# Router products with both weight parts in one stationary, and ranks in five products a chunk

### What is the reference?

```python
x = x + tanh(g_xattn[0]) * xattn(layernorm(x), ctx_2048, Wq, Wk, Wv)   # 32 heads of 16, 361 keys a batch
h = layernorm(x)                                                       # 1600 x 512
router_logits = h @ router_w.T                                         # 1600 x 8
topk_vals, topk_ids = top_k(router_logits, 1)
xs = h * sigmoid(topk_vals)
for e in range(8):
    routed += where(topk_ids == e, silu_mul(xs @ w_gate_up[e]) @ w_down[e], 0)   # hidden width 1024
x = x + tanh(g_ffn[0]) * (routed + silu_mul(h @ shared_gate_up) @ shared_down)
```

### What was edited?

The high and low parts of the router's weights stand next to each other in one tensor, and each product of the logits takes both as one stationary of 16 columns. For each 128 rows of the contraction there are two products (activation high, activation low) in place of three, so 8 a chunk part and not 12; the result has 16 rows, also holds the low by low term, and is copied and turned back as 16 rows. VectorE takes the logits with a reduction that adds the two halves, in place of a copy. The ranks of the four batches of a chunk stand side by side in 32 columns: one product with the triangular matrix, three with ones on ever fewer columns, and one that broadcasts the running count, 5 in all in place of 14.

```diff
@@ -266,7 +266,7 @@
 def lay_out_routing(k, sb):
     N, E = k.N, k.E
     k.w_router_raw = sb("w_router_raw", [P, k.KD, E], F32)
-    k.wrT = [sb(f"w_router_{p}", [P, k.KD, E], F32R) for p in ("hi", "lo")]
+    k.wrT = sb("w_router_split", [P, k.KD, 2, E], F32R)
     k.logits = sb("logits", [N, CT, E], F32)
     k.top = sb("top", [N, CT, E], F32)
     k.top_index = sb("top_index", [N, CT, E], U32)
...
@@ -1172,9 +1173,10 @@
     wait_route_bank(k, w, c, CT)
     for chunk, columns, place in token_parts(k, k.CW * c, k.CW * c + k.CW):
         for i in range(k.KD):
-            for n, (a, x) in enumerate(PAIR):
-                made = PE.matmul(bank[0:k.E, place], k.wrT[a][:, i, :], turned_part(k, c, chunk, x)[:, i, columns],
-                                 start=(i == 0 and n == 0), stop=(i == k.KD - 1 and n == 2))
+            both = k.wrT[:, i].rearrange("p s e -> p (s e)")
+            for x in range(2):
+                made = PE.matmul(bank[0:2 * k.E, place], both, turned_part(k, c, chunk, x)[:, i, columns],
+                                 start=(i == 0 and x == 0), stop=(i == k.KD - 1 and x == 1))
     made.then_inc(k.logits_made, 1)
 
 
...
@@ -1182,9 +1184,10 @@
     bank = route_bank(k, c, CT + 1)
     w.wait_ge(k.logits_copied, c + 1)
     wait_route_bank(k, w, c, CT + 1)
+    E2 = 2 * k.E
     for i in range(CT):
-        turned = PE.transpose(bank[0:k.N, k.E * i:k.E * i + k.E], k.logitsT[:, k.N * i:k.N * i + k.N],
-                              k.ident32[0:k.E, 0:k.E])
+        turned = PE.transpose(bank[0:k.N, E2 * i:E2 * i + E2], k.logitsT[:, k.N * i:k.N * i + k.N],
+                              k.ident32[0:E2, 0:E2])
     turned.then_inc(k.logits_turned, 1)
 
 
...
@@ -1193,13 +1196,12 @@
     w.wait_ge(k.moe_constants, k.n_moe_constants)
     w.wait_ge(k.rt_small, ROUTE_V * c + 13)
     wait_route_bank(k, w, c, CT + 2)
-    for i in range(CT):
-        terms = [(k.before, k.onehot[:, i, :])] + [(k.ones16, k.onehot[:, m, :]) for m in range(i)]
-        terms.append((k.ones16, k.counted[:, c % 2, :]))
-        for n, (a, x) in enumerate(terms):
-            ranked = PE.matmul(bank[0:k.N, k.E * i:k.E * i + k.E], a[:], x, start=(n == 0),
-                               stop=(n == len(terms) - 1))
-    ranked.then_inc(k.ranked, 1)
+    places = bank[0:k.N, 0:CT * k.E].rearrange("n (j e) -> n j e", j=CT)
+    PE.matmul(places, k.before[:], k.onehot[:], start=True, stop=False)
+    for m in range(1, CT):
+        PE.matmul(places[:, m:CT, :], k.ones16[:], k.onehot[:, 0:CT - m, :], start=False, stop=False)
+    counted = k.counted[:, c % 2, :].unsqueeze(1).to_broadcast([k.N, CT, k.E])
+    PE.matmul(places, k.ones16[:], counted, start=False, stop=True).then_inc(k.ranked, 1)
 
 
 def pe_route(k, PE, w, c, step):
...
@@ -1226,7 +1228,7 @@
 def act_route_logits(k, A, w, c):
     w.wait_ge(k.logits_made, c + 1)
     w.wait_ge(k.logits_turned, c)
-    A.activation(k.logitsT, route_bank(k, c, CT)[0:k.E, 0:k.CW], ACT.Copy).then_inc(k.logits_copied, 1)
+    A.activation(k.logitsT, route_bank(k, c, CT)[0:2 * k.E, 0:k.CW], ACT.Copy).then_inc(k.logits_copied, 1)
 
 
 def act_route_gate(k, A, w, c):
...
@@ -1267,8 +1269,8 @@
 def dve_route_top(k, V, w, c):
     before = ROUTE_V * c
     w.wait_ge(k.logits_turned, c + 1)
-    V.tensor_copy(k.logits[:], route_bank(k, c, CT + 1)[0:k.N, 0:CT * k.E]
-                  .rearrange("n (j e) -> n j e", j=CT)).then_inc(k.rt_small, 1)
+    halves = route_bank(k, c, CT + 1)[0:k.N, 0:2 * CT * k.E].rearrange("n (j s e) -> n j e s", j=CT, s=2)
+    V.tensor_reduce(k.logits[:], halves, AX.X, ADD).then_inc(k.rt_small, 1)
     w.wait_ge(k.rt_small, before + 1)
     for i in range(CT):
         V.max(k.top[:, i, :], k.logits[:, i, :]).then_inc(k.rt_small, 1)
```

More of the change, by code:

```diff
@@ L242, in late @@
         return sb(name, shape, dt)
-    k.logitsT = k.rows[0][0:k.E, 0:k.CW]
+    k.logitsT = k.rows[0][0:2 * k.E, 0:k.CW]
     k.none_fill = k.rows[0].bitcast(I32)[:, 0:k.E * k.CAP // P]
@@ L668, in act_attention @@
             w.wait_ge(k.router_in, 16)
-            A.activation(k.wrT[0][:], k.w_router_raw[:], ACT.Copy).then_inc(k.router_high, 1)
+            A.activation(k.wrT[:, :, 0, :], k.w_router_raw[:], ACT.Copy).then_inc(k.router_high, 1)
         for c, o in route_offsets(s):
@@ L851, in dve_attention @@
             w.wait_ge(k.router_high, 1)
-            V.tensor_tensor(k.wrT[1][:], k.w_router_raw[:], k.wrT[0][:].bitcast(F32), SUB).then_inc(k.router_low, 1)
+            V.tensor_tensor(k.wrT[:, :, 1, :], k.w_router_raw[:], k.wrT[:, :, 0, :].bitcast(F32),
+                            SUB).then_inc(k.router_low, 1)
         for c, o in route_offsets(s):
```

### Where does the old version spend its time?

One profiled execution on the slowest core, in us unless ns is written; L12 is line 12 of the kernel. 1 busy time (PEld: TensorE's weight loads), 2 busy tenths in 40 slices (PEclk: granted clock), 3 DMA queues, 4 the chain that ended last, 5 costly groups with the idle time before them and its releaser, 6 DMA issues. The chain is left out here.

```text
span 971.6 us, 24830 instructions
## 1 busy us (share of the span) xinstructions
PE 945.1 (97%) x10541; PEld 783.8 (81%) x10541; DVE 625.5 (64%) x1450; ACT 548.7 (56%) x839; POOL 173.9 (18%) x206
## 2 busy tenths in 40 slices
PE   5999999999999999999889999999999999999997
PEld 4777767777777777777777998999988988988886
DVE  6887655856558655676566444344577777777774
ACT  4677676677676677676632121221356666666653
POOL 1002121121113122113242300000111123112211
PEclk9999999999999999999999999999999999999999
DMA  8454634655445655356462311011387787788762
GB/s 315 103 117 91 110 85 91 142 95 107 88 104 133 146 89 117 76 101 139 100 139 97 90 31 36 23 44 56 125 253 216 236 239 231 215 235 240 225 208 63
DMA packets 175403, 129.98 MB, mean 134 GB/s; under 512 B 114610, under 2 KB 152498, under 8 KB 175288
## 3 DMA queue, kind: packets, MB, share of 16 engines
q1 hardware_dynamic: 165864, 108.60, 45.2%
q0 software_dynamic: 6544, 16.46, 5.5%
q10 hardware_dynamic: 2880, 3.29, 1.0%
HBM read 88.79 MB, written 13.56 MB: 105 GB/s over the span
## 5 line engine op out<-in xcount | busy, mean ns | idle before, releaser
L585 PE MATMUL bank<-arena_f32r 128*128 128x512 f32 (+1 forms) x1308 | 331.2, 403 | 13.0 <-DVE arena_f32r L948 11.4
L585 PEld LDWEIGHTS bank<-arena_f32r 128*128 128x128 f32 (+1 forms) x1308 | 231.9, 183 | 75.4 <-DVE arena_f32r L900 10.6
L779 ACT ACTIVATE probs<-score_banks 128x1600 f32<-128x1600 f32 x96 | 144.9, 1509 | 46.6 <-PE score_banks L604 46.1
L1691 ACT ACTIVATE hT_hi<-arena_f 128x224 fp32r<-128x224 f32 (+2 forms) x96 | 42.2, 441 | 117.4 <-DVE arena_f L1702 117.4
L1630 PE MATMUL bank<-xnT,arena_f32r 128*128 128x224 f32 (+1 forms) x720 | 103.5, 295 | 0.0
L1630 PEld LDWEIGHTS bank<-xnT,arena_f32r 128*128 128x128 f32 x720 | 97.8, 192 | 1.9 <-issue 0.8
L1702 DVE TENSOR_TENSOR arena_f<-bank,arena_f 128x224 f32<-128x224 f32 (+2 forms) x93 | 41.2, 443 | 65.8 <-PE bank L1630 65.3
L619 PEld LDWEIGHTS bank<-probs,values 128*17 128x17 f32 (+1 forms) x3072 | 63.6, 97 | 23.4 <-issue 21.5
L619 PE MATMUL bank<-probs,values 128*17 128x100 f32 (+1 forms) x3072 | 79.1, 251 | 0.8 <-ACT probs L779 0.8
L1056 POOL TENSOR_TENSOR heads_out<-heads_out,inv_sum 100x256 f32<-100x256 f32 x30 | 30.3, 1010 | 209.1 <-DVE inv_sum L1019 209.1
L1592 DVE TENSOR_TENSOR arena_f32r<-arena_f,arena_f32r 128x1024 fp32r<-128x1024 f32 x43 | 52.7, 1225 | 18.7 <-ACT arena_f32r L1585 18.7
(11 more groups left out here) (282 smaller groups left out, 1803.4 us busy)
## 6 DMA issues: line engine op xcount, KB each, us to landing
arena_f<-L_ffn_w_gate_up SPq DMA_DIRECT2D x48, 512.0 KB, 4.5
arena_f<-L_ffn_w_down SPq DMA_DIRECT2D x24, 512.0 KB, 4.0
arena_f<-ctx SPq DMA_DIRECT2D x15, 722.0 KB, 4.3
w_raw<-L_ffn_w_gate_up SPq DMA_DIRECT2D x16, 512.0 KB, 4.0
w_raw<-L_ffn_w_down SPq DMA_DIRECT2D x8, 512.0 KB, 5.4
x_all<-x SPq DMA_DIRECT2D x8, 400.0 KB
x_rows<-x_all SPq DMA_DIRECT2D x4, 800.0 KB
x_all<-x_rows POOLq DMA_DIRECT2D x4, 768.0 KB, 6.4
```

What stands on the lines that cost most here:

```text
L585: product = PE.matmul(bank[0:rows, :], src[:, j, 0:rows], weight, start=(m == 0), stop=(m == 11))
L779: A.activation(k.probs[n % 2][:], k.score_banks[:, :, 0:GH * k.N].rearrange("p j (r n) -> p j r n", r=GH), ACT.Exp, scale=float(HD) ** -0. ...
L1691: A.activation(k.hT[it % 2][0][:, j, 0:width], k.hidden[j][:, 0:width], ACT.Copy).then_inc(r.h_high, 1)
```

### What were the times without the change?

| what | before |
|---|---|
| median of three executions | 971.75 us |
| profiled execution, span | 971.6 us |
| TensorE matmul busy (PE) | 945.1 us, 97% |
| TensorE weight load busy (PEld) | 783.8 us, 81% |
| VectorE busy (DVE) | 625.5 us, 64% |
| ScalarE busy (ACT) | 548.7 us, 56% |
| GpSimd busy (POOL) | 173.9 us, 18% |

### Faster or slower?

| what | before | after |
|---|---|---|
| median of the timed executions | 971.75 us | 969.07 us |
| all of them | 970.72 to 972.86 us (7) | 968.37 to 970.25 us (7) |
| profiled execution, span | 971.6 us | 967.0 us |
| TensorE matmul busy (PE) | 945.1 us | 939.2 us |
| TensorE weight load busy (PEld) | 783.8 us | 779.7 us |

A forecast was written before the change was run, and what follows sets the result against it. TensorE was taken to bound the kernel wherever the change acts. Logits 3.3 us and ranks 1.7 us, less perhaps 0.1, make about 4.9 us; less 0.7 us for longer waits, 4.2 us off: 967.5 us, range 965.6 to 970.3.

The forecast's parts named there:

- TensorE sets the time, so what leaves its stream arrives at the end: Whole kernel: TensorE, busy 405.8 of the last 411 us, bounds it, so time taken off passes to the end almost whole.
- Four of twelve logit products a chunk part, 3.3 us in all: Routing logits: four fewer products save 0.7 us; small products in three chunks go too; about 3.3 us over four chunks.
- a stationary of 16 columns streams at the pace of 8: Logit products: the wider stationary changes output rows, not columns streamed, so nothing was counted for it.
- Nine fewer rank products a chunk, 1.6 us: Routing ranks: nine of fourteen products fewer save 0.43 us a chunk, 1.7 us in all, less perhaps 0.1 us.
- 0.7 us taken off for waits that grow: Routing steps and score products: TensorE arrives earlier and waits more for ScalarE, VectorE or softmax, giving back 0.7 us.
- The strongest way to the other side: Logit products: wider stationary or broadcast and strided operands stream slower, three times a column giving about 978 us; slower: 0.06.

### Why was the prediction right, with one term missing?

The forecast was 967.5 us within 965.6 to 970.3, faster by over 0.2%. It came out at 969.07 us for 971.75, 0.24% faster. Direction and range held; the likeliest time was 1.6 us too low. The main cause of the gain is TensorE's shorter stream: 64 matmuls fewer on an engine that is busy 97% of the span, which alone brings the same instructions 2.4 us closer together over the first two of the four chunks of routing. The main cause of the gain's being 2.7 us and not 4 to 5 is a stall of 2.4 us near 470 us, in which TensorE waited for its own instructions. The forecast knew nothing of that stall; the range held because it was wide enough for it.

- **TensorE sets the time, so what leaves its stream arrives at the end.** Right. With the stall out of the way (one reload of rows issued 16 slots later, which alone is worth nothing: 971.49 against 971.53 us) the changed kernel took 967.57 us against 971.53 and, once more, 966.96 against 971.77, ratios 0.9956 [0.9943, 0.9968] and 0.9948 [0.9935, 0.9962].
- **Four of twelve logit products a chunk part, 3.3 us in all.** Right in size: the trace shows 0.78 and 0.75 us for the first two chunks, which makes 3.1 us for four if the other two are like them. That a stationary of 16 columns streams at the pace of 8 held: 0.157 us a product of 352 columns, for 0.155.
- **Nine fewer rank products a chunk, 1.6 us.** Right: 0.41 us for each of the first two chunks, 1.6 us for four. The copied logits of 16 rows took 493 ns on ScalarE for 492, VectorE's reduction 218 ns for the copy's 184.
- **0.7 us taken off for waits that grow.** Neither shown nor excluded. The sum was 4.9 us without it and 4.2 with it; with the stall gone two rounds of timing read 4.0 and 4.8 us, and the same instructions in the traces stand 4.2 to 5.1 us closer together, depending on which profile of the kernel of before is taken. No wait is seen to grow much: those of TensorE before the logits (0.8 us) and before their turning back (0.6 us) kept their lengths, that before the ranks went from 0.7 to 0.8 us, and one for VectorE's low part fell from 1.6 to 1.0 us, though it also varies without the change.
- **What was missing: the instruction stream as a thing that must itself be fetched.** The change removes 34 matmuls ahead of 470 us, and with them moves the cuts between the blocks in which TensorE's instructions arrive. One block fell due while a reload of 768 KB and a weight load of 512 KB filled the DMA engines; two fetches lie 9 us apart, with 237 matmuls between them where 123 are the mean, and the engine stood still from 470.4 to 472.8 us after the 21st of 32 like products. A second profile shows it again, 2.7 us long. The kernel of before, given 94 idle transposes so that its cuts fall the same way, broke off at the same 21st product and took 974.62 us for 971.22; given 128, a whole block, it took 971.21. Moving only the reload, or only the cuts (34 idle transposes in a pause of TensorE: 967.24 us), removed the stall and brought the time to about 967 us. Two independent cures of the same stall make the cause shown. From the traces the stall costs 2.6 and 3.0 us. Part of the timed gain of the cures may be the clock's: a fall of it to half costs 1.5 us, and by the mean granted clock (0.999 in seven of eleven executions, for three of 64 of the kernel of before at 0.999 or more) it came less often with the reload moved.
- **The strongest way to the other side,** a slower pace for the wide stationary, did not come to pass: the eight products of a chunk part kept the pace of the twelve.

What stays open: with 16, 18, 34 or 94 idle transposes at the head, executions spread over 3.9 to 6.5 us, and two profiles lose 3.6 us near 122 us, where ScalarE waits 2.4 us longer for the turning of keys by DMA and TensorE's clock then falls to half. The times of those runs say little of the work itself: each half of the change read 0.9998 there, and 0.9961 and 0.9974 without the transposes and with the reload moved. That the block cuts at that place delay the transfer is a guess; the same wait is 0.2 to 1.2 us long in kernels without added transposes. Whether the reload alone, or only together with the weight load ahead of it, holds up the fetch is also open.

### What carries over to other kernels?

On an engine with a long unrolled program, the number of instructions ahead of a crowded transfer is a parameter: after any edit, look for a wait in the middle of like instructions that the profile puts down to "issue", so to nothing it shows, and at when the instruction queue's packets start. If one is late, move the large transfer by a few slots, or pad inside a pause, and test it against a control of one whole block. And before calling a small gain lost, compare the starts of the same instruction on both sides of each edit: it shows what each part brought and where it was given back.

### What did the runs show of the hardware?

TensorE's block fetch (0.02 MB, once for some 123 matmuls) can be held up by ordinary transfers, and the engine then stood still for 0.9 to 2.7 us. In the three profiles with the stall, 233 to 245 matmuls, nearly two blocks' worth, ran between the start of the fetch before and the stop, and it took 2.3 to 2.5 us from the late packet's start until the engine went on (from 470.46 to 472.78 us in the changed kernel).

A pause of 2 us on TensorE had the clock fall to half in some executions and not in others, in the same code. In the kernel before (windows, busy time of each engine, then the granted clock):

```profile
467.20:469.00 1.80, 0.00 (x0) 0.00 (x0) 1.66 (x6) 1.76 (x2) 0.09 (x1) 1.00 0.28 57
470.00:473.00 3.00, 3.00 (x34) 2.25 (x26) 1.57 (x3) 1.19 (x1) 1.34 (x2) 0.50 1.24 161
475.00:478.00 3.00, 3.00 (x75) 2.42 (x73) 0.62 (x2) 1.99 (x3) 1.29 (x4) 1.00 0.26 94
```

After the same wait of 2.0 us the changed kernel with 34 transposes at the head kept the full 2.4 GHz in its profile: the stretch of 19.0 us around this place took 17.5. Of its twelve executions, three had a mean granted clock of 1.000 and six of 0.996. In the changed kernel as it is, the clock stayed full after that wait and fell after the stall, from 473.6 us. Such a fall alone moves a profile by 1.5 us, half of what the change brought.
